# Convolution and mixture-of-experts block: where the sums of the first four heads are held, and when they are added and stored

### What does this kernel compute?

```python
def _L0_conv_ref(x, w3, w7, w15, w_mix):        # x (4, 512, 16, 32), read as b, l, h, d
    x_flat = x.reshape(b, l, h * d).transpose(0, 2, 1)
    outs = [_causal_dwconv(x_flat, w) for w in (w3, w7, w15)]
    y = jnp.concatenate(outs, axis=1)
    y = y.reshape(b, h, 3 * d, l).transpose(0, 3, 1, 2)
    return jnp.einsum('blhm,dm->blhd', y, w_mix)

def _L0_ffn_ref(hidden_states, gate_w, w1, w2, w3):   # 8 experts, top 2, 512 -> 1024 -> 512
    ...
    h = silu(einsum('nf,efh->enh', x, w1)) * einsum('nf,efh->enh', x, w3)
    y = einsum('enh,ehf->enf', h, w2)
    return einsum('enf,ne->nf', y, full_w)

x = x + _L0_conv_ref(_ln_c(x), w3, w7, w15, w_mix)
t = _to_tokens(x)
t = t + _L0_ffn_ref(_ln_t(t), gate_w, w1, w2, w3)
x = _from_tokens(t, x)
```

### What does the change do?

The sums of heads 0 to 3 go to banks 4, 5, 2 and 3, which nothing else uses before the 16th step, instead of taking turns in banks 0 and 1. VectorE adds none of them while steps 0 to 14 run. After `x_low(15)` it adds all five, p = 0 to 4, and behind them it makes `wc_lo` of the 16th step (t = 15), which stood ahead of them at t = 14. SyncE issues the joint loads of heads 2 to 5 with no store between them, and then, at t = 15, four stores of sums and the store of the spare rows together. TensorE's first wait for a free bank is that of p = 6.

```diff
--- before.py
+++ after.py
@@ -80,6 +80,10 @@
 
 def moment_bank(n):
     return 7 if n % 2 and n < 8 or n == NT - 2 else 4
+
+
+def conv_bank(p):
+    return (4, 5, 2, 3)[p] if p < LONG - 1 else p % 2
 
 
 def logit_bank(n):
@@ -402,11 +406,8 @@
 
             join_halves(0)
             join_halves(1)
-            for p in range(LONG - 1):
-                store_sum(p)
-                if p + 2 < LONG + 1:
-                    join_halves(p + 2)
-            sp.dma_start(out[TOKENS:, :], XT[0][:].rearrange("p b i -> p (b i)")).then_inc(spare_st, 16)
+            for p in range(2, LONG + 1):
+                join_halves(p)
             for t in range(NS * LONG, STEPS + 2):
                 if t == STEPS - 1:
                     sp.wait_ge(step_ps, STEPS - 1)
@@ -419,6 +420,10 @@
                     load_unit(0, 3)
                 if t - 2 * LONG + 1 < NBLK:
                     join_halves(t - 2 * LONG + 1)
+                if t == NS * LONG:
+                    for p in range(LONG - 1):
+                        store_sum(p)
+                    sp.dma_start(out[TOKENS:, :], XT[0][:].rearrange("p b i -> p (b i)")).then_inc(spare_st, 16)
                 for p in ended(t - 1):
                     store_sum(p)
                 for n in posts(t - 1):
@@ -927,9 +932,9 @@
                 pe.wait_ge(wc_lo_out, t + 1)
                 p = t // NS if t < NS * LONG else t - 2 * LONG
                 opens, closes = t >= NS * LONG or t % NS == 0, last_step(p) == t
-                if opens and p >= 2:
+                if opens and p > LONG:
                     pe.wait_ge(resid, p - 1)
-                out_bank = B[p % 2][:].rearrange("p (b i) -> p b i", i=P)
+                out_bank = B[conv_bank(p)][:].rearrange("p (b i) -> p b i", i=P)
                 at_col = 0
                 runs = chunks(t)
                 for m, (n, blk, _, count) in enumerate(runs):
@@ -1325,7 +1330,8 @@
 
             def add_conv(p):
                 dve.wait_ge(step_ps, last_step(p) + 1)
-                ins = dve.tensor_tensor(XT[p][:], B[p % 2][:].rearrange("p (b i) -> p b i", i=P), XT[p][:], ALU.add)
+                ins = dve.tensor_tensor(XT[p][:], B[conv_bank(p)][:].rearrange("p (b i) -> p b i", i=P), XT[p][:],
+                                        ALU.add)
                 ins.then_inc(resid, 1)
 
             def t_stats(n):
@@ -1436,7 +1442,8 @@
             x_scales(1)
             x_stats(2)
             for t in range(NS * LONG):
-                wc_low(t + 1)
+                if t + 1 < NS * LONG:
+                    wc_low(t + 1)
                 if t + 2 < NBLK:
                     x_join(t + 2)
                 if t + 3 < NBLK:
@@ -1444,9 +1451,9 @@
                 if t + 2 < NBLK:
                     x_scales(t + 2)
                 x_low(t + 1)
-                for p in ended(t - 1):
-                    if p < LONG - 1:
-                        add_conv(p)
+            for p in range(LONG):
+                add_conv(p)
+            wc_low(NS * LONG)
             dve.wait_ge(consts, CONSTS)
             dve.tensor_scalar(minus_token[:], tokid[:], -1.0, None, ALU.mult).then_inc(minus_made, 1)
             then_next(dve.tensor_tensor(upto_e[:], rank8[:].unsqueeze(1).broadcast_to([P, E, E]),
@@ -1459,7 +1466,8 @@
             dve.tensor_reduce(quarter[:], fold[:, 0:P // BLOCK], AX_X, ALU.add)
             for t in range(NS * LONG, STEPS - 1):
                 for p in ended(t - 1):
-                    add_conv(p)
+                    if p >= LONG:
+                        add_conv(p)
                 for n in posts(t - 1):
                     t_join(n)
                 for n in posts(t):
```

### What did one profiled run look like?

One profiled execution on the slowest core, in us unless ns is written; L12 is line 12 of the kernel. 1 busy time (PEld: TensorE's weight loads), 2 busy tenths in 40 slices (PEclk: granted clock), 3 DMA queues, 4 the chain that ended last, 5 costly groups with the idle time before them and its releaser, 6 DMA issues.

```text
span 737.5 us, 9835 instructions
## 1 busy us (share of the span) xinstructions
PE 705.3 (96%) x3646; PEld 582.1 (79%) x3647; DVE 386.9 (52%) x792; ACT 321.0 (44%) x523; POOL 308.1 (42%) x292
## 2 busy tenths in 40 slices
PE   3999999999998999999999999999999999999995
PEld 2777788788996788788887887888788878878884
DVE  7889757847485337533553563256435535652410
ACT  5787365646642425324433444153344334443310
POOL 5336212102576272327532843473368337441102
PEclk9999999989999999999999999999999999999998
DMA  7425877892244823172337415540734274152013
GB/s 252 73 56 100 156 161 156 162 369 100 50 136 131 258 55 125 36 252 56 129 74 223 141 28 170 141 139 22 236 79 137 65 229 132 47 157 29 4 16 44
DMA packets 57750, 90.88 MB, mean 123 GB/s; under 512 B 8880, under 2 KB 43056, under 8 KB 51552
## 3 DMA queue, kind: packets, MB, share of 16 engines
q1 hardware_dynamic: 45728, 71.64, 31.8%
q0 software_dynamic: 11248, 18.06, 13.9%
q10 hardware_dynamic: 720, 0.46, 0.2%
HBM read 64.11 MB, written 17.63 MB: 111 GB/s over the span
## 4 chain that ended last, share of the span: by engine, by line
PE 83%; DVE 10%; ACT 3%; issue 3%; DMA 1%; POOL 0%; POOLq 0%; DVEq 0%; ACTq 0%
PE bank L1097 20%; PE bank L1098 20%; PE bank L1099 20%; PE bank L950 4%; PE bank L951 3%; PE bank L952 3%; PE bank L1025 3%; DVE w_lo L359 2%; PE bank L972 2%; PE bank L1174 1%; DVE bn L1275 1%; ACT w_hi L354 1%; PE bank L965 1%; DVE xs_parts L1317 1%; DVE mv L1284 1%
## 5 line engine op out<-in xcount | busy, mean ns | idle before, releaser
L1097 PE MATMUL bank<-xT_hi,w_hi 128*128 128x512 f32 (+1 forms) x505 | 190.7, 378 | 0.3 <-DVE h L1577 0.3
L1098 PE MATMUL bank<-xT_lo,w_hi 128*128 128x512 f32 (+1 forms) x505 | 190.4, 377 | 0.0
L1099 PE MATMUL bank<-xT_hi,w_lo 128*128 128x512 f32 (+1 forms) x505 | 190.4, 377 | 0.0
L557 POOL DMA_INDIRECT xg<-xn_rows,block_i x112 | 123.2, 1100 | 100.5 <-DVE bank L1562 66.2
L551 POOL DMA_INDIRECT out_x<-y,dst_i x32 | 59.1, 1847 | 162.0 <-DMA out_x<-y,dst_i 106.7
L1577 DVE TENSOR_TENSOR h<-bank,h 128x512 f32<-128x512 f32 (+1 forms) x64 | 42.3, 660 | 146.4 <-PE bank L1099 145.8
L359 DVE TENSOR_TENSOR w_lo<-w_raw,w_hi 128x2048 fp32r<-128x2048 f32 x46 | 105.2, 2287 | 17.2 <-ACT w_hi L354 17.2
L1097 PEld LDWEIGHTS bank<-xT_hi,w_hi 128*128 128x128 f32 x505 | 94.8, 188 | 17.8 <-DVE h L1577 0.5
L1099 PEld LDWEIGHTS bank<-xT_hi,w_lo 128*128 128x128 f32 x505 | 94.8, 188 | 17.3
L1098 PEld LDWEIGHTS bank<-xT_lo,w_hi 128*128 128x128 f32 x505 | 94.8, 188 | 17.0
L1099 PE MATMUL bank<-w_hi,hT_lo 128*128 128x512 f32 x242 | 94.9, 392 | 0.0
(11 more groups left out here) (209 smaller groups left out, 939.8 us busy)
## 6 DMA issues: line engine op xcount, KB each, us to landing
w_raw<-in_units SPq DMA_DIRECT2D x46, 1024.0 KB, 6.6
joint<-xs_parts SPq DMA_DIRECT2D x64, 128.0 KB, 3.7
out_x<-XT SPq DMA_DIRECT2D x17, 256.0 KB, 3.5
XT<-in_x SPq DMA_DIRECT2D x16, 256.0 KB, 6.6
xn_rows<-xnb SPq DMA_DIRECT2D x16, 256.0 KB, 2.5
raw_front<-in_units SPq DMA_DIRECT2D x2, 1024.0 KB, 8.8
xg<-xn_rows,block_i POOLq DMA_INDIRECT x112, 2.6
gate_row<-gate_rows,gate_i POOLq DMA_INDIRECT x32
```

Of the source, the lines that this page charges most:

```text
L557: pool.indirect_dma_start(out=blocks, out_offset=None, in_=xn_blocks, in_offset=bass.IndirectOffsetOnAxis(ap=index, axis=0)).then_inc(land ...
L1097: pe.matmul(bank, stationary[0], moving[0], start=start, stop=False)
L1098: pe.matmul(bank, stationary[0], moving[1], start=False, stop=False)
L1099: return pe.matmul(bank, stationary[1], moving[0], start=False, stop=stop)
```

### How fast was the old version?

| what | value |
|---|---|
| device time, three runs | 735.18 us median (735.08 to 739.57) |
| the profiled execution | 739.2 us, its span 737.5 us |
| busy share of the span | TensorE 96%, VectorE 52%, ScalarE 44%, GpSimd 42% |
| 40 to 60 us | TensorE 19.12 us busy, VectorE 18.50, ScalarE 16.11, GpSimd 7.53 |
| 100 to 110 us | TensorE 10.00 us busy, VectorE 4.63, ScalarE 6.87, GpSimd 1.69 |
| granted TensorE clock, both stretches | 1.00 |

### What was predicted before the run?

The prediction took a VectorE and TensorE loop to bound the kernel until about 68 us, then TensorE without a gap. 735.2 - 2.0 (early adds) + 3.7 (stall) = 736.9, stated as 736.6 us, range 733.6 to 739.4 us.

### Faster or slower?

Run time went up by 0.75%.

| | kernel before | changed kernel |
|---|---|---|
| device time, median of 5 executions | 735.2 us (735.08 to 739.57) | 741.83 us (740.52 to 743.52) |
| ratio | | 1.0075, 95% interval 1.0047 to 1.0103 |
| the profiled execution, and its span | 739.2 us, 737.5 us | 741.83 us, 740.1 us |
| its mean granted TensorE clock | 0.990 | 0.985 |
| 40 to 60 us, TensorE busy | 19.12 us | 19.89 us |

By the medians the change made the kernel slower by 6.6 us; the ratio stands for 5.5 us (3.5 to 7.6). The two differ mainly because about a third of the executions of before take some 4 to 5 us longer than the rest, which a median leaves out. The two profiled spans differ by only 2.6 us, because the execution of before that was profiled is one of these longer ones, some 4 us above the median. What makes them longer is part of the answer.

The account below looks back on a forecast made before the run.

Parts of the forecast that it names:

- the sum: Whole kernel: 735.2 us less 2.0 early gain plus 3.7 TensorE standstill is 736.9 us, stated as 736.6 us.
- The bound of the early part: Until about 68 us: VectorE and TensorE loop bounds the kernel; removing four adds from steps 3 to 12 saves 2.0 us.
- The wait at the border: Before TensorE's 16th step: it stands still from 72.65 to about 76.3 us, 3.7 us, for five adds and weight remainder.
- Wait less gain: Across early steps and the start of the 16th: 3.7 us of TensorE standstill against 2.0 us saved by removed adds.
- What is won or lost at the border reaches the end: From the 16th step: TensorE runs without a gap, so each microsecond won or lost there reaches the end.
- the rival: 16th step: early gain lost, stall about 4 us, TensorE at half rate for 7 us; near 743.5 us, chance 0.05.
- The forecast's way to slower: 16th step: stall about 4 us without early gain, then half clock for the 7 us step; near 743.5 us, chance 0.05.
- What costs nothing, as forecast: Under the 16th step: the burst of stores, the adds' own banks and VectorE's small constants have room, costing nothing.

### Why was the prediction wrong?

The forecast was 736.6 us, no change, in a range of 733.6 to 739.4 us; the kernel took 741.83 us beside 735.2 us, ratio 1.0075 (1.0047 to 1.0103). The direction of each part was right. The step that failed is the sum: it charges the wait of TensorE and puts the loss of TensorE's clock at nothing, both behind the wait (1.5 us measured) and near 157 us (up to 4.6 us), and these two are most of the loss.

**The main cause of the outcome** is the place of one VectorE instruction: the weight remainder of the 16th step stands behind the five adds. With only that put back, and the new banks, the late adds and the burst of stores kept, the kernel took 735.86 us, ratio 0.9975 (0.9954 to 0.9997). With only that moved in the kernel before, it took 742.85 us, ratio 1.0070 (1.0042 to 1.0099), about the same as the whole change. TensorE waits for it and is idle, and its clock falls; ten filler matmuls in that wait, with the instruction left where the change put it, brought the kernel to 737.98 us, ratio 1.0016 (0.9992 to 1.0040).

**The bound of the early part: right.** It was read as a loop of VectorE and TensorE, with the adds of the first four heads inside. From the end of the first head's sum to the end of the fifth's, TensorE took 45.6 us in both traces of the kernel before and 43.7 us in the changed one, 1.9 us less; the forecast said 2.0. In the three variants with late adds it took 44.0 us, with the weight remainder at either place, so the gain is 1.6 to 1.9 us. Another 0.8 us of the traced early gain is luck: the first matmuls, 0.43 us apart, lasted 5.3 us in both traces of before and 3.6 us in the changed kernel. They lasted only 2.7 us in two variants of before whose code is the same up to there.

**The wait at the border: there, but mis-sized.** Forecast 3.7 us, measured 2.6 (69.50 to 72.35, less one matmul of 0.24). The forecast had VectorE done with the last block of x 1.3 us before the 15th step ends; it was done 1.9 us before (67.81 against 69.74 us). It waited 1.78 us for ScalarE's part of the block, so ScalarE set that time. And the five adds took 3.0 us instead of the 3.4 counted, as back to back each costs 0.60 us. Wait less gain comes to +0.7 us, where the prediction had +1.7: by waits alone this change would have cost under a microsecond.

**What is won or lost at the border reaches the end: right, on a wrong reading.** The forecast said that TensorE runs without a gap from the 16th step on. It stands idle for 1.2 us just before 87.5 us in the kernel before, and in the changed kernel likewise. But from the border to 151 us every trace took 71.4 us, so the time is carried on whole.

**The clock at the border: put into the rival, left out of the sum.** After the idle 2.6 us TensorE ran at half rate for 3.4 us, with matmuls 0.43 us apart, and the 16th step took 8.31 us from its first to its last convolution matmul instead of 6.77, 1.5 us more. With ten filler matmuls in the wait, so that the useful matmuls started as late but TensorE was never idle, the clock stayed at 1.00 and 1.3 us came back. This agrees with the Trainium skill, TensorE: Matmul & The Clock Gate, Part 1, which describes 1.2 GHz as the default and says that "activity releases the throttle". The forecast's way to slower, at 743.5 us, had the right event, a clock that falls in the wait, but assumed a stall of 4 us, no early gain and half rate for 7 us. Its own terms do not give its figure: 735.2 + 4 + 3.5 = 742.7 us for 7 us at half rate, 746.2 us for the whole step run so. That it lies near the measured time is luck, and it was given a chance of 0.05.

**The clock near 157 us: the term that was missed altogether.** TensorE is idle there for 1.5 us and then has small matmuls (16 of 8 columns), in either kernel. In different executions the lower level then lasts 0, 3.4, 6.9 or 10.2 us, and the stretch takes 21.1, 22.7, 24.4 or 25.7 us. By their mean clock (0.993 or 0.994), 41 of 64 executions of before lose nothing there. None of these was traced, so this is inferred. The profiled execution of before has 737.5 us of span, 3.45 us of clock lost there, mean 0.990; without them the mean would be 0.994 to 0.995 and the span 737.5 - 3.3 = 734.2 us, and the 41 have spans of 732.8 to 734.9 us. All five executions of the changed kernel had 0.985 to 0.989. Of this the border explains 1.7 / 740 = 0.002. The shortest of the five spans, 738.8 us, is still 3.3 us above the 740.1 - 4.6 = 735.5 us that the traced one would have with nothing lost here, so each of them very likely lost clock in the late stretch; the one trace shows 10.2 us. A typical execution of before against the profiled one of the change is then 1.5 us at the border (2.3 us, less the 0.8 of luck) and 25.7 - 21.1 = 4.6 us here, an estimate of 6.1 of the 6.6 us measured.

The base of the prediction could have told: the profiled execution took 739.2 us and the median was 735.2. The trace was that of an execution with 6.9 us at half rate, while the sum was laid on a median without them. In the clock row of the profile's page the slice from 147.5 to 165.9 us holds the only 8 among the 9s besides the last slice; windows of 5 us show 0.61 and 0.70 there.

**What costs nothing, as forecast:** the burst of stores, the new banks and the small constants behind the adds. With all of them in place and the weights first, TensorE went on 0.24 us after the last matmul of the 15th step, and took the same 71.4 us from the border to 151 us.

**What stays open** is why the late loss comes so much more often after the change. In the kernel before 23 of 64 executions had a mean clock of 0.990 or less. In the two kernels where TensorE idles at the border it was five of five (the change) and seven of eight (the remainder alone moved), of which the border itself explains 0.002. With the wait filled by matmuls it was one of twelve. With a shift of 1.2 us in the kernel before, without an idle wait, it was two of twelve, and with the weights first also two of twelve. The idle border so goes with the late loss, but the filler moves all that follows by 1.2 us too, and the kernel with the weights first lost 10.2 us near 157 us in its trace with no idle border. Timing matters as well: no execution of before has a mean clock of 0.991 or 0.992, and in each of the four variants without an idle wait six to nine of twelve have. But place in time alone does not decide: the changed kernel with weights first and a pad of 2.4 us, which puts the rest back to its old times, gave 736.96 us with six of twelve at 0.992. The rule behind the draw is not shown.

### What carries over to other kernels?

When an instruction is moved behind a block of work, look at who waits for it first: here one 1.5 us instruction that gates TensorE's next step was queued behind 3 us of adds that gate nobody soon, and the wait and the slow clock behind it undid a real gain of 1.6 to 1.9 us. Cost an idle gap of TensorE as the gap plus the half-rate time behind it, here 2.6 + 1.5 us. And where the profiled execution lies 4 us off the median, find in its clock windows which stretch makes the difference before a forecast is laid on either.

### What did the runs show of the hardware?

- A gap of 2.4 to 2.6 us in otherwise dense matmuls brought the lower clock level for 3.4 us in both kernels that had it; the same gap filled with ten matmuls of 512 columns did not.
- In the changed kernel the clock was at the lower level already by the first matmul behind the gap (0.43 us spacing from 72.92 us on). With the weights alone moved it fell only at about 75 us, a microsecond after TensorE had started again (0.52 in 75 to 77 us).
- The rate of the first matmuls is not in the clock rows: they stand 0.43 us apart, as at the lower level, for 2.7 to 5.3 us in the eight traces, while the granted clock reads 1.00 (13 to 16 us and 16 to 19.6 us in the kernel before). Two traces can so differ by a microsecond that no clock figure shows.
- The late loss comes in four sizes, 0, 3.4, 6.9 and 10.2 us at the lower level, each costing about 1.5 us more than the one before. The Trainium skill, TensorE: Matmul & The Clock Gate, Part 1, calls the number of slow matmuls at a kernel's start "run-variable". The traces agree, with 2.7 us of them in two variants of before and 5.3 us in both traces of before; and the same holds here for the stretch near 157 us, with spans of 732.8 to 739.5 us for the unchanged program.
- In the trace without a late loss the next stretch with gaps, from 222 us on, had the longer one: its granted clock was 0.56 in 222 to 226 us and 0.59 in 226 to 230 us, where the kernel before had 1.00 and 0.73. It lost 3.4 us of clock there, the other seven traces 1.7 us. An execution can so lose elsewhere part of what it saved.
